# Source and target numbers as two rows, spread over the partitions by three TensorE passes

**Profiler page.** How to read it: one execution, slowest core, us unless ns; L and a number is a source line. 1 busy time by engine, 2 the same in 40 slices (tenths; PEclk the granted TensorE clock), 3 DMA queues, 4 the chain that set the end, 5 groups by cost and what they waited for, 6 DMA issues and landing times.

```text
span 110.2 us, 1908 instructions; the slowest of 8 cores (109.0 to 110.2 us)
## 1 busy us (share of the span) xinstructions
PE 100.4 (91%) x660; PEld 84.4 (77%) x660; DVE 71.3 (65%) x249; ACT 67.9 (62%) x192; POOL 28.1 (25%) x57
## 2 busy tenths in 40 slices
PE   5999998899999999899999999999989999999600
PEld 2389876699787347687999999999788989989400
DVE  0843987899762544447574847557894767978960
ACT  3027989434574298378777787976578171576650
POOL 6974501960000006220000000000463305050550
PEclk9999999999999999999999999999999999999965
DMA  3999993000000000000000000000000000000004
GB/s 72 134 273 286 321 324 150 3 3 0 0 0 6 3 0 0 0 0 0 0 0 6 0 0 0 0 0 6 0 3 0 0 0 6 0 3 0 0 33 158
DMA packets 2458, 4.93 MB, mean 45 GB/s; under 512 B 528, under 2 KB 1168, under 8 KB 2448
## 3 DMA queue, kind: packets, MB, share of 16 engines
q1 hardware_dynamic: 2160, 4.74, 14.8%
q10 hardware_dynamic: 288, 0.07, 0.3%
HBM read 4.28 MB, written 0.52 MB: 44 GB/s over the span
## 4 chain that ended last, share of the span: by engine, by line
PE 70%; DVE 13%; ACT 9%; POOL 3%; issue 2%; ACTq 0%; DVEq 0%
PE ps L668 29%; PE ps L466 5%; PE ps L454 4%; ACT gate_t L1024 2%; DVE stats L1247 2%; PE ps L514 2%; PE ps L713 2%; PE ps L475 2%; PE ps L649 2%; PE ps L798 2%; PE ps L788 2%; PE ps L839 2%; PE ps L811 2%; PE ps L806 2%; PE ps L816 2%
## 5 line engine op out<-in xcount | busy, mean ns | idle before, releaser
L1024 ACT ACTIVATE gate_t<-ps,gate_bias 128x128 f32<-128x128 f32 (+3 forms) x72 | 26.0, 423 | 8.3 <-PE ps L668 8.0
L668 PE MATMUL ps<-hid,lw 128*128 128x128 f32 (+2 forms) x96 | 15.8, 307 | 0.6 <-DVE hid L1327 0.6
L668 PEld LDWEIGHTS ps<-hid,lw 128*128 128x128 f32 x96 | 13.5, 191 | 1.8 <-DVE hid L1327 1.5
L668 PE MATMUL ps<-h_all,lw 128*128 128x256 f32 (+1 forms) x40 | 12.0, 448 | 0.0
L668 PEld LDWEIGHTS ps<-h_all,lw 128*128 128x128 f32 x40 | 7.5, 189 | 3.8 <-issue 2.6
L416 POOL TENSOR_TENSOR rstd<-var_eps,mhalf 128x4 f32<-128x4 f32 x1 | 1.1, 1147 | 31.1 <-DVE var_eps L1368 31.1
L1033 ACT ACTIVATE tanh_c<-gate_t 128x128 f32<-128x128 f32 (+2 forms) x18 | 6.2, 343 | 4.5 <-DVE gate_t L1317 3.7
L992 ACT ACTIVATE log_var<-moments,ln_eps 128x2 f32<-128x2 f32 x14 | 4.1, 293 | 6.8 <-DVE moments L1253 6.8
L668 PE MATMUL ps<-h_quads,lw 128*128 128x128 f32 x60 | 8.1, 277 | 0.0
L668 PE MATMUL ps<-h_thirds,lw 128*128 128x168 f32 x44 | 7.7, 310 | 0.0
L668 PEld LDWEIGHTS ps<-h_quads,lw 128*128 128x128 f32 x60 | 7.4, 192 | 0.3 <-DVE h_quads L1327 0.3
(11 more groups left out here) (220 smaller groups left out, 247.0 us busy)
## 6 DMA issues: line engine op xcount, KB each, us to landing
lw<-lstm_w SPq DMA_DIRECT2D x3, 512.0 KB, 10.7
wl<-late SPq DMA_DIRECT2D x1, 704.0 KB, 10.2
xT<-xt SPq DMA_DIRECT2D x2, 256.0 KB, 4.3
x<-xn SPq DMA_DIRECT2D x1, 512.0 KB, 7.1
out<-o_s SPq DMA_DIRECT2D x2, 256.0 KB, 2.2
lw<-lstm_w SPq DMA_DIRECT2D x1, 256.0 KB, 7.2
we<-early SPq DMA_DIRECT2D x1, 192.0 KB, 5.3
rb<-row_bias SPq DMA_DIRECT2D x1, 192.0 KB, 6.0
```

What stands on the lines that cost most here:

```text
L668: m = mm(gate_at(k, g, q), lw[:, mat, q, :], h, start=opens and opens_bank(k, q), stop=True, skip_group_check=True)
L1024: m = activation(gate_out(k, g, q), gate_at(k, g, q), ACT.Tanh, scale=0.5 if p == 1 else 0.25, bias=gate_bias[:, p - 1, q:q + 1])
```

**Starting point.**

| what | before |
|---|---|
| device time, median of 3 (range) | 111.84 us (111.72 to 111.91) |
| the profiled execution's own time | 112.0 us |
| its span in the trace | 110.2 us |
| busy: PE, DVE, ACT, POOL | 91%, 65%, 62%, 25% of the span |
| chain that ended last: PE, DVE, ACT, POOL | 70%, 13%, 9%, 3% of the span |
| warming passes L466 | 12, from 1.11 us |
| edge number DMA, 130 KB | 2.3 us from issue to landing |
| query weight DMA, 64 KB | 2.5 us from issue to landing |

**Computes.**

```python
Xq = (H @ W_lin.T).reshape(bt, n, h, dh)
Xv = (H @ W_val.T).reshape(bt, n, h, dh)
e = einsum('behd,hd->beh', leaky_relu(Xq[:, src] + Xq[:, dst], 0.2), a) + log(A0[src, dst] + EPS)
m = segment_max(e, src)
ex = exp(e - m[src])
attn = ex / segment_sum(ex, src)[src]
Y = segment_sum(attn[..., None] * Xv[:, dst], src)
x = layernorm(x + Y @ W_out.T)
# then x = layernorm(x + L1(x)), (x + L2(x)), (x + L3(x)): windowed LSTMs, graph convolution, causal attention
```

**Patch.** Source and target numbers come as two rows of 256 (`ends`, 2 KB) on ScalarE's queue. DVE puts them with the edge number into a three-row bf16 tile `parts`. Three PE passes multiply it with a constant tile `weigh`: two give, for each of the 256 edges, a column of key, source and target; one gives the row of keys on all partitions. DVE copies the columns to SBUF and compares against the key row in PSUM. GpSimd makes three of the four one-hot tiles, DVE the fourth. The first input transfer holds group 0 and the query weight (320 KB), the second group 1. Four warming passes run before the three passes and one after; then come both groups' queries, and then the sort. On DVE the low part of the first queries now stands before the copy to `endsT`, and the head columns `a_heads` after both low parts.

```diff
@@ -30,7 +30,7 @@
...
 NEG = -1e30
-WARM_UP = 12
+WARM_UP = (4, 1)
 STRIP = 32
...
@@ -80,11 +80,13 @@
...
-        xT = sb_early("xT", [P, B, P])
+        xT0 = sb_early("xT0", [P, GRP + 1, P])
+        xT1 = sb_early("xT1", [P, GRP, P])
+        x_of = (xT0, xT1)
+        wq = xT0[:, GRP, :]
         x0 = sb("x0", [P, B, P])
         x0_hi, x0_lo = sb("x0_hi", [P, B, P], F32R), sb("x0_lo", [P, B, P], F32R)
-        idx_i = sb("idx_i", [P, E + 2 * EC], I32)
-        wq = sb("wq", [P, P])
+        ends_i = sb("ends_i", [2, E], I32)
         we = sb("we", [P, 4 * P])
...
@@ -110,10 +112,9 @@
...
-        key_row = sb("key_row", [P, E])
-        key_col = sb("key_col", [P, EC])
-        idx_col = sb("idx_col", [P, 2, EC])
-        idx_pool = sb("idx_pool", [P, 2, EC])
+        parts = sb("parts", [3, E], BF16)
+        weigh = sb("weigh", [3, P + 2], BF16)
+        ends_col = sb("ends_col", [P, EC, 3])
         rank = sb("rank", [P, EC])
...
@@ -305,11 +306,9 @@
...
         def _(sp):
-            sp.dma_start(idx_i[:], idx).then_inc(S["s_idx"], 16)
-            for g in range(G):
-                sp.dma_start(xT[:, g * GRP:(g + 1) * GRP, :], xt[g]).then_inc(s_xt[g], 16)
-                if g == 0:
-                    sp.dma_start(we[:, 0:P], early[:, 0:P]).then_inc(S["s_adj"], 16)
+            sp.dma_start(xT0[:], first).then_inc(s_xt[0], 16)
+            sp.dma_start(xT1[:], xt1).then_inc(s_xt[1], 16)
+            sp.dma_start(we[:, 0:P], early[:, 0:P]).then_inc(S["s_adj"], 16)
             sp.dma_start(we[:, P:], early[:, P:]).then_inc(S["s_early"], 16)
...
@@ -359,12 +358,10 @@
...
-            pool.wait_ge(S["s_idx"], 16)
-            done(nc.gpsimd.tensor_copy(idx_pool[:].rearrange("p k c -> p (k c)"), idx_i[:, E:E + 2 * EC]))
-            for c in range(EC):
-                for k in range(2):
-                    m = nc.gpsimd.tensor_scalar(end_oh[:, k, c, :], node_row[:], idx_pool[:, k, c:c + 1], None,
-                                                ALU.is_equal)
+            pool.wait_ge(S["cols_ok"], 1)
+            for k, c in ((0, 0), (1, 0), (0, 1)):
+                m = nc.gpsimd.tensor_scalar(end_oh[:, k, c, :], node_row[:], ends_col[:, c, 1 + k:2 + k], None,
+                                            ALU.is_equal)
             m.then_inc(S["onehot_ok"], 1)
...
@@ -466,20 +463,27 @@
...
             pe.wait_ge(S["warm_ok"], 1)
-            keep_warm(WARM_UP, bank(1, 3))
+            keep_warm(WARM_UP[0], bank(1, 3))
+            pe.wait_ge(S["parts_ok"], 1)
+            for c in range(EC):
+                mm(ps[:, 6, E + 4 * c:E + 4 * c + 3], parts[:, c * P:(c + 1) * P], weigh[:, P - 1:P + 2], start=True,
+                   stop=True)
+            mm(ps[:, 6, 0:E], weigh[:, 0:P], parts[:], start=True, stop=True).then_inc(S["cols_mm"], 1)
+            keep_warm(WARM_UP[1], bank(1, 3))
...
                 for b in range(GRP):
-                    m = mm(tile(bank(g, 0), b), xT[:, g * GRP + b, :], wq[:], start=True, stop=True)
+                    m = mm(tile(bank(g, 0), b), x_of[g][:, b, :], wq, start=True, stop=True)
                 m.then_inc(S["q_mm"], 1)
-            pe.wait_ge(S["s_wq"], 16)
             queries(0)
+            queries(1)
...
             pe.wait_ge(S["onehot_ok"], 1)
+            pe.wait_ge(S["onehot_dve"], 1)
             for c in range(EC):
...
@@ -518,7 +522,6 @@
...
             edge_features(0, q_hi, "qhi_ok")
-            queries(1)
             edge_features(0, q_lo, "qlo_ok")
...
@@ -921,7 +924,7 @@
...
             copy, activation = nc.scalar.copy, nc.scalar.activation
-            act.dma_start(wq[:], w_q).then_inc(S["s_wq"], 16)
+            act.dma_start(ends_i[:], ends).then_inc(S["s_ends"], 16)
             act.dma_start(cst[:], const).then_inc(S["s_const"], 16)
...
@@ -946,6 +949,7 @@
...
             high_queries(0)
+            high_queries(1)
             act.wait_ge(S["ones_ok"], 1)
...
@@ -953,7 +957,6 @@
...
             copy(by_src[:], ps[:, 7, :]).then_inc(S["row_ok"], 1)
-            high_queries(1)
             keep_features(0)
...
@@ -1127,33 +1130,35 @@
...
-            dve.wait_ge(S["s_idx"], 16)
+            v.memset(weigh[:, 0:P], 1.0)
+            done(v.memset(weigh[:, P:P + 2], 0.0))
+            v.memset(weigh[0:2, 0:P], 0.0)
+            done(v.memset(weigh[0:2, P + 1:P + 2], 1.0))
+            v.memset(weigh[0:1, 0:P], float(E))
+            v.memset(weigh[0:1, P:P + 1], 1.0)
+            v.memset(weigh[0:1, P + 1:P + 2], 0.0)
             dve.wait_ge(S["iota_ok"], 1)
-            v.tensor_copy(idx_col[:].rearrange("p k c -> p (k c)"), idx_i[:, E:E + 2 * EC])
-            done(v.scalar_tensor_tensor(out=key_row[:], in0=idx_i[:, 0:E], scalar=float(E), in1=e_row[:],
-                                        op0=ALU.mult, op1=ALU.add))
-            done(v.scalar_tensor_tensor(out=key_col[:], in0=idx_col[:, 0, :], scalar=float(E), in1=e_col[:],
-                                        op0=ALU.mult, op1=ALU.add))
+            done(v.tensor_copy(parts[:], e_row[0:3, :]))
+            dve.wait_ge(S["s_ends"], 16)
+            v.tensor_copy(parts[0:2, :], ends_i[:]).then_inc(S["parts_ok"], 1)
+
+            dve.wait_ge(S["cols_mm"], 1)
+            v.tensor_copy(ends_col[:], ps[:, 6, E:E + 4 * EC].rearrange("p (c k) -> p c k", c=EC)[:, :, 0:3])\
+                .then_inc(S["cols_ok"], 1)
+            dve.wait_ge(S["cols_ok"], 1)
             for c in range(EC):
-                done(v.tensor_scalar(perm[:, c, :], key_row[:], key_col[:, c:c + 1], None, ALU.is_lt, ALU.add,
+                done(v.tensor_scalar(perm[:, c, :], ps[:, 6, 0:E], ends_col[:, c, 0:1], None, ALU.is_lt, ALU.add,
                                      accum_out=rank[:, c:c + 1]))
...
             m.then_inc(S["perm_ok"], 1)
+            v.tensor_scalar(end_oh[:, 1, 1, :], node_row[:], ends_col[:, 1, 2:3], None,
+                            ALU.is_equal).then_inc(S["onehot_dve"], 1)
...
             for c in range(EC):
-                m = v.tensor_scalar(src_wide[:, c, :], ones[:], idx_col[:, 0, c:c + 1], None, ALU.mult)
+                m = v.tensor_scalar(src_wide[:, c, :], ones[:], ends_col[:, c, 1:2], None, ALU.mult)
             m.then_inc(S["swide_ok"], 1)
-            dve.wait_ge(S["s_const"], 16)
-            dve.wait_ge(S["heads_ok"], 2)
-
-            done(v.tensor_scalar(a_heads[:], head_of[:], a_col, None, ALU.mult))
-            for g in range(G):
-                v.tensor_copy(a_pad[:, g, g * HEADS:(g + 1) * HEADS], a_heads[:]).then_inc(S["apad_ok"], 1)
-            dve.wait_ge(S["sorted_ok"], 1)
-            v.tensor_copy(endsT, ps[:, 1, 0:E]).then_inc(S["ends_ok"], 1)
-
             def low_queries(g):
...
@@ -1164,7 +1169,14 @@
...
             low_queries(0)
+            dve.wait_ge(S["sorted_ok"], 1)
+            v.tensor_copy(endsT, ps[:, 1, 0:E]).then_inc(S["ends_ok"], 1)
             low_queries(1)
+            dve.wait_ge(S["s_const"], 16)
+            dve.wait_ge(S["heads_ok"], 2)
+            done(v.tensor_scalar(a_heads[:], head_of[:], a_col, None, ALU.mult))
+            for g in range(G):
+                v.tensor_copy(a_pad[:, g, g * HEADS:(g + 1) * HEADS], a_heads[:]).then_inc(S["apad_ok"], 1)
             for n in range(2 * G):
...
@@ -1529,8 +1541,7 @@
...
     shared = {
-        "idx": cat(wide(src), src.reshape(-1, P).T, dst.reshape(-1, P).T),
-        "w_q": np.ascontiguousarray(np.asarray(L0_gnn_W_lin).T),
+        "ends": np.ascontiguousarray(np.stack([src, dst])),
         "early": cat(adj, np.asarray(L0_gnn_W_val).T, np.asarray(adj).T, np.asarray(L0_gnn_W_out).T),
...
@@ -1543,12 +1554,14 @@
...
         part = x[c * B:(c + 1) * B]
-        per_core.append({"xt": np.ascontiguousarray(part.reshape(B // GRP, GRP, P, P).transpose(0, 3, 1, 2)),
+        turned = part.transpose(2, 0, 1)
+        per_core.append({"first": cat(turned[:, 0:GRP], np.asarray(L0_gnn_W_lin).T[:, None, :]),
+                         "xt1": np.ascontiguousarray(turned[:, GRP:]),
                          "xn": np.ascontiguousarray(part.transpose(1, 0, 2)), **shared})
...
```

More of the change, by code:

```diff
@@ L42, with build @@
 THIRD_PITCH = 132
-def build(nc, B, E, HEADS, SKIPS, xt, xn, idx, w_q, early, late, lstm_w, lbias, row_bias, const, out):
+def build(nc, B, E, HEADS, SKIPS, first, xt1, xn, ends, early, late, lstm_w, lbias, row_bias, const, out):
     G = B // GRP
@@ L190, in build @@
         x1_shift = sb("x1_shift", [P, GRP])
-        names = ("warm_ok s_idx s_wq s_adj s_early s_late s_x0 s_rows s_const s_lb swide_ok rbhi_ok u_ok x2w_ok "
+        names = ("warm_ok s_ends parts_ok cols_mm cols_ok onehot_dve s_adj s_early s_late s_x0 s_rows s_const s_lb swide_ok rbhi_ok u_ok x2w_ok "
                  "ident_ok ones_ok iota_ok mask_ok heads_ok own_dve own_pool var_ok powered_ok x1s_ok x1shift_ok rstd_ok perm_ok onehot_ok "
@@ L503, in values @@
                 for b in range(GRP):
-                    m = mm(tile(bank(g, 1), b), xT[:, g * GRP + b, :], wval, start=True, stop=True)
```

(3 more changed lines are left out.)

**Effect.** The kernel needs nearly the same time, 0.24% more.

The changed kernel takes 112.07 us (median of 20) against 111.77 us (median of 20) before it on the same chips: a ratio of 1.0024, 95% interval 1.0014 to 1.0034. It is slower by a quarter of a per cent.

What follows compares the result with a forecast made beforehand. The prediction took TensorE, held by its warming passes, to bound the first 11 us. Sort 0.55 us earlier plus 0.89 us of queries gone made 1.4 us, cut to 1.3 for the clock: 110.5 us, between 109.6 and 111.8.

Steps and rivals of the forecast that it cites:

- What bounds the kernel there: First 11 us: TensorE sets the pace; warming, not the edge numbers (one-hot tiles done at 6.34 us), holds the sort back.
- What is saved behind the sort: Behind the sort: the second group's queries leave the chain there, saving 0.89 us of the 1.4 us in all.
- When the edge numbers come: Kernel start: numbers land near 2.9 us, spreading runs at 3.2 to 3.7, fifth warming pass until 4.1.
- the low clock "until about 6.4 us": Queries from 4.1 us: eleven passes at some 0.2 us until 6.4, the last five at 0.11 until 7.0; sort 0.55 us earlier.
- 0.1 that was set aside: Start of the kernel: a little taken off the 1.4 us gain for a possibly later clock rise, leaving 1.3.
- The way to a slower kernel that it named: Sort and edge features: clock rises only near 11 us, some 4 us at half pace lose 2 us, time 112.4; slower 0.14.
- The second input transfer, the other way to no gain that it named: Before the queries' end: if it still landed at 7.7 us, queries would end at 8.6 and the gain be nil; no separate chance.

**Why the prediction was wrong.**

The main cause of the measured outcome: fewer warming passes left breaks in TensorE's work between 3 and 4.7 us, on five cores while it waited for the edge numbers and on two while it waited for the input, and with such breaks its clock rose from 1.2 to 2.4 GHz late and at a different time on each core, 6.8 to 9.6 us instead of 4.3 to 6.95. On the slowest core the queries and most of the sort ran at half pace, until 9.6 us, and what the change saves was given back there. Two measurements show it from both sides. The changed kernel with six warming passes instead of four ahead of the spreading (the three short passes that spread the edge numbers over the partitions), so that no idle time was left ahead of the queries, took 110.68 us, 1.4 us less than with four, and its clock rose by 6.7 us on all cores. The old kernel with nothing changed but a break of 1.14 us among its warming passes took 113.32 us, 1.4 more than without (111.88 us in the same session; 0.3 of the 1.4 is that its warming ended later), and its clock rose at 7.5 to 9.2 us.

Point by point:

- **What bounds the kernel there: right.** The prediction said that warming held the sort back and the edge numbers did not. After the change the one-hot tiles were done at 5.54 us, 2.5 us before the sort began on the slowest core.
- **What is saved behind the sort: right, and undersized.** It counted 0.89 us for the second group's queries. From the sort's end to the kernel's end the mean over the cores fell from 101.24 to 100.05 us, by 1.19. The other 0.3 is in the second group's edge features, whose eight passes took 1.24 us and take 0.94 now; in the kernel before TensorE's weight loads for edge features waited 0.2 us for the queries' high part and 0.2 us for their low part.
- **When the edge numbers come: off on most cores.** It had them at 2.9 us and the spreading at 3.2. On three cores they were there by 2.2 us. On five they landed at 2.9 to 3.4, VectorE's conversion took another 0.28 to 0.50, and the spreading started at 3.5 to 3.8. That made the idle time on these five. The first input, with which the prediction had queries start at 4.1 us, let them start at 4.3 and 4.7 on two others. The prediction saw a gap but gave it a tenth of a microsecond.
- **The step that failed: the low clock "until about 6.4 us".** The prediction said that the queries would run at the low clock until about 6.4 us and fast from there, and so took for the rise about the time at which the old kernel's warming ended (6.42 us). In the old kernel the rise was at 6.9 us on the core that was read and at 4.3 to 6.95 over the cores; in the changed one it was at 9.6 us on the slowest core. 3.2 us more at half pace is 1.6 us of work not done; with queries starting at 4.26 instead of 4.1, the sort ended at 10.11 us where the prediction's terms give 8.3 (7.0 plus 1.31 for the sort). Take 1.8 us for that, give back 0.3 behind the sort and 0.1 that was set aside, and 110.5 becomes 111.9, against 112.07 measured as the median; that the two are so close is in part luck, as the execution in which the 10.11 was read took 111.8.
- **The way to a slower kernel that it named was the one that came, with a smaller size.** It named a late rise of the clock after less work and a gap, had it near 11 us where it came at 9.6, and the time at 112.4 us, and gave all ways to slower 0.14. It read one core's trace. The time is that of the slowest of eight, so what counts is the latest rise: the median core did get faster (109.7 to 109.45 us of span), and the spread within a run doubled from 0.9 to 1.95 us.
- **The second input transfer, the other way to no gain that it named, held nothing back.** Placed second in its queue it landed at 4.6 to 5.6 us instead of 7.7. With six warming passes, when the clock rose early, it did hold one core back: it landed at 6.39 us there, and TensorE waited for it for 0.98 us.

Two rivals were measured and fell. Query passes in place of dense ones are not the reason by themselves: with five more dense passes (warming passes of 512 columns) behind the spreading, up to about the point where warming had ended before, the clock still rose as late as 9.5 us and the kernel took 112.83 us. Nor is the place of the second queries: back between the first group's edge features, where they were before, they made it 112.44 us. With five warming passes in the old kernel, which leaves a break of 1.2 to 2.5 us, it took 113.99 us and the clock rose as late as 12 us; that is the same direction, with less warming and a longer break at once.

What stays open: why one core's clock rises before another's after the same break. Within the changed kernel a core's rise does not follow from its own idle time alone (core 3 had none and rose at 7.2 us, core 5 had 0.52 us and rose at 6.8, core 4 had only 0.35 us, ahead of its queries, and rose at 9.6). On core 4 the rise came 5.3 us after the end of its break, which is within what the kernel before shows from its first pass on (3.2 to 5.8 us); it looks as if such a break could make the wait for the clock begin again, but after the short break in the old kernel one core rose only about 1.3 us later. The comparison between kernels is shown, one core's case is not, and a break ahead of the queries was never tried alone. The three-row spreading passes were never taken apart from idle time either: 0.37 us of them without idle time did no harm.

**What to carry to other kernels.**

While a kernel warms TensorE up, count its idle time and not only its passes: here two more warming passes that filled a break were worth 1.4 us, and five more behind the break cost some 0.6 us (the ratios 1.0078 and 1.0024). Warm until the first real input has landed on the slowest core, and read the landing on every core: with only four or five warming passes ahead of it, queries started anywhere from 3.9 to 4.8 us in the changed kernel and from 4.4 to 5.8 us in the old one. In a program on eight cores look at the spread of the cores beside the median: a change that helps the typical core and widens the spread can be slower.

**What the runs showed of the hardware that I had not expected.**

- The recorded granted clock read 1.00 in the first 7 us, while a query pass took 0.21 us there and 0.11 us later. The start-up clock had to be read from the pace.
- A break of 0.56 us among the warming passes moved the latest rise of the eight cores by 0.6 us (to 7.6), one of 1.14 us by 2.2 us (to 9.2), more than its own length, in one profiled execution each. Once the clock was up, a wait of 0.98 us on one core did not bring it down. The Trainium skill, "TensorE: Matmul & The Clock Gate", section "HAM oscillation — how this bites in real kernels", tells of a clock that is up and falls again while TensorE waits long for a transfer. No run here shows such a fall for a transfer; the traces show one only behind TensorE's last pass (before: last pass over at 104.2 us, granted clock 0.89 from 105 to 106 us and 0.50 from 106 us on). What the runs show besides is the other side, a clock still low, for which 1.14 us of idle time cost 1.4 us.
- One 2 KB transfer, the first of its queue, was in use by 2.2 us on three cores and landed at 2.9 to 3.4 us on five in the same execution. Small transfers at the start differ between cores by more than a microsecond.
